# GpSimd adds up g over the pixels and scales the kept y in a two-layer 1x1 convolution kernel

## The chip, the cores and the metric

The kernel runs on one core of a Trainium2 chip. The metric is the device time of one execution in microseconds, lower is better. A core has TensorE (PE: matrix products into PSUM; its weight loads stand apart as PEld), VectorE (DVE), ScalarE (ACT), GpSimd (POOL) and SyncE (SP), which here issues every DMA. Each engine runs its own instruction stream in order and waits for the others at semaphores. GpSimd works on SBUF only.

## The reference: what is computed

Inputs: x of 32 samples, 256 channels, 56 x 56 = 3136 pixels, f32. Layer 0 turns the channels by u, clips, quantises to 8 bits with a step taken over all samples, and turns back. Layer 1 is an attention over covariances:

```python
# layer 0, im = relu(x) as [256, 32*3136]
p = clip(u.T @ (im - mean), -cv, cv)
q = round((p - dmin) * scale) / scale + dmin      # dmin, scale per row over all samples
y = u @ q;  y = y - mean(y) + mean(im)
# layer 1, per sample
h = relu(bn(w_conv1 @ y));  g = relu(bn(w_dr @ h + b_dr))         # 256 and 128 channels
gc = g - mean over pixels(g);  cov = gc @ gc.T / 3136             # 128 x 128
r = sum_h w_row[c, j, h] * bn(cov)[c, h] + b_row
out = y * sigmoid(w_fc @ r + b_fc)
```

So cov needs the sum of products g g^T over the pixels of a sample, and for its centring the sum s of g over the pixels: cov is proportional to g g^T - s s^T / 3136.

## The kernel before

There are three stages. The first (to about 563 us) computes p for all samples, keeps 4 samples in SBUF (`p_res`) and writes 28 to HBM (`p0_dram`); in it GpSimd does the low halves of x (L310, `xl`). The second (to about 770 us) reads them back to sum the quantised values, prepares the weights, and makes y of 3 of the samples ahead of time (`MADE`, the kept y, which stays in `p_res`). The third does the rest and is what the change touches.

In the third stage a sample is a phase of `CH` = 7 steps s = 0 to 6, each with a chunk of pixels: widths 512 (four times), 384, 384 and 320, that is 4, 4, 4, 4, 3, 3, 3 tiles of 128 pixels (the last has 64). `phases()` runs 34 phases, and `HEAD` = 3 pairs of them and the last ones are written out while the middle is a loop. The steps are a software pipeline written out by hand: in step s of a phase

- VectorE quantises (L1227) and converts to f16 (`convert`, L1220, semaphore `q_converted`) the chunk two steps ahead (`LEAD`),
- TensorE makes z of chunk s (`wide`, L1090), ScalarE turns it into h (`h32`, L1160) and its f16 high half (`hh`, L1165), VectorE makes the low half (`hl`, L1249, `low_half_of_h`),
- TensorE makes d of chunk s - 1 (`reduced`, L1018), pixels in partitions; VectorE turns it into g with max(d, bias) in `g32` (L1261, `rectified_g`, semaphore `d_read`); `g32` is one buffer for all chunks,
- ScalarE makes the high half of g of chunk s - 2 in `gg` (L1152), VectorE the low half (L1271, `low_half_of_g`, semaphore `g_split`), and TensorE adds to the covariance in `cov_ps` (`covariance`),
- TensorE makes y of the chunk 11 steps back, i.e. 4 steps into the phase after (`outputs`, L1067, `Y_LAG` = 4), and ScalarE scales it by the attention into the output buffer (L1204). For samples whose y was kept (`made`, the first three) nothing is multiplied; ScalarE scales one half (L1198) and VectorE the other (L1351) in 4 of the 7 steps.

`has_no_y` is true in the phases before y of a chunk is made by TensorE. Each tile of `gg` holds 128 columns high half, 128 low half and two columns of 1.0. So `covariance` issues two matmuls per tile: L1000 gives high x high, high x low and the high half's sum (257 columns), L1003 adds the low half's sum (one column, with weights of its own). After the last chunk, at s == 1 of the next phase, VectorE (`sums_of_covariance`) copies the cross term to `hl_sb` (L1279), makes `dg`, the diagonal of -s/M (L1280), copies s to `s_sb` (L1282) and adds the two parts in `a_sb` (L1284). At s == 2 TensorE's `spread` transposes `hl_sb` as an ordinary matmul (L1030) and spreads s over all partitions (L1031); VectorE puts cov together (L1289, L1293) and multiplies by the row weights (L1297), at s == 3 by the last weights (`weighted`, L1308 and L1312); TensorE's `logits` (L1078) and ScalarE's sigmoid follow at s == 4.

In a phase with y, VectorE's order in a step is: quantise, convert, low half of g (at s == 1 low half of g stands ahead of the quantisation), the sums of the covariance, low half of h, rectified g. Without y it is low half of g, convert, rectified g, low half of h, sums, scaling of kept y. SyncE issues the loads of chunks and one store per sample; for kept samples the store waits on `made_scaled`. GpSimd has no program in the third stage.

## Time and profile before

| | |
|---|---|
| median of 3 runs | 1863.67 us (1863.25 to 1864.05) |
| the profiled execution | 1863.55 us, span 1861.5 us |
| TensorE busy | 1695.1 us (91%), mean granted clock 0.954 |
| VectorE busy | 1571.5 us (84%) |
| ScalarE busy | 1481.1 us (80%) |
| GpSimd busy | 460.5 us (25%), all of it before 560 us |

The span goes from the first to the last instruction of the profiled execution; its time holds 2.05 us around it. A row of a group of instructions has line, engine, operation, what is written <- what is read, shape and count, then busy us and mean ns of one, then the idle time before them and what ended it. In rows in order of time the first number is the start in us, the second the duration. Matmuls are pipelined: the time that one costs is the distance of two starts, not its duration.

### The profile page before, as it was taken

The numbers are of one execution on the slowest core, as the hardware profiler recorded it, in microseconds if no ns is written. First come the engines' busy times: TensorE is split into PE (matmuls) and PEld (weight loads), VectorE is DVE, ScalarE is ACT, GpSimd is POOL, SyncE is SP. The second block draws the span as 40 slices with busy tenths as digits, with TensorE's granted clock in tenths as the row PEclk, the third lists the DMA queues.
The fourth block names the chain that finished last, engine by engine and source line by source line (L and its number), as shares of the span: only waits on it lengthen the run. The fifth ranks groups of instructions, "written<-read, shape, count | busy, mean of one in ns | idle before, by whom it ended". The sixth has DMA issues, their size and how long they took to land.

```text
span 1861.5 us, 40140 instructions
## 1 busy us (share of the span) xinstructions
PE 1695.1 (91%) x13394; PEld 1315.0 (71%) x13394; DVE 1571.5 (84%) x2887; ACT 1481.1 (80%) x2257; POOL 460.5 (25%) x136
## 2 busy tenths in 40 slices
PE   7999999999993235588999999999999999999999
PEld 8999999999992012366576666666666766767665
DVE  6888888888887889788988888888888888888886
ACT  7777777777778997788878788888788787887886
POOL 7888888888880000000000000000000000000000
PEclk9999999999996557699999999999999999999999
DMA  9998998998999999405546455455464464554535
GB/s 334 374 376 303 373 373 307 373 367 312 372 356 402 430 430 429 196 1 220 174 162 236 164 186 209 164 211 186 156 234 168 169 230 158 196 199 166 214 140 208
DMA packets 141137, 477.38 MB, mean 256 GB/s; under 512 B 10657, under 2 KB 33569, under 8 KB 126369
## 3 DMA queue, kind: packets, MB, share of 16 engines
q1 hardware_dynamic: 141088, 476.75, 69.4%
q8 instruction: 28, 0.46, 0.1%
q14 instruction: 21, 0.16, 0.0%
HBM read 284.04 MB, written 192.68 MB: 256 GB/s over the span
## 4 chain that ended last, share of the span: by engine, by line
PE 51%; DVE 1%; issue 0%; ACT 0%; DVEq 0%; ACTq 0%
PE y_ps L1067 16%; PE z_ps L1090 16%; PE d_ps L1018 12%; PE cov_ps L1000 5%; PE ch_ps L1078 1%; PE ch_ps L1031 0%; PE ch_ps L1030 0%; DVE hl L1249 0%; PE y_ps L1047 0%; DVE q L1227 0%; DVE g L1261 0%; PE cov_ps L1003 0%; DVE gg L1271 0%; PE z_ps L1047 0%; DVE p_res L1351 0%
## 5 line engine op out<-in xcount | busy, mean ns | idle before, releaser
L310 POOL TENSOR_TENSOR xl<-early,xh 128x1568 fp32r<-128x1568 f32 x128 | 459.6, 3591 | 96.6 <-ACT xh L265 96.6
L1090 PE MATMUL z_ps<-qr,wh 128*128 128x512 f16 (+1 forms) x880 | 307.4, 352 | 1.3 <-ACT h L1160 1.3
L1090 PE MATMUL z_ps<-qr,wl 128*128 128x512 f16 (+1 forms) x880 | 307.7, 353 | 0.0
L1249 DVE TENSOR_TENSOR hl<-h,hh 128x1024 f16<-128x1024 f32 (+2 forms) x224 | 243.8, 1089 | 75.0 <-ACT hh L1165 74.8
L265 ACT ACTIVATE xh<-early 128x1568 fp32r<-128x1568 f32 x128 | 194.2, 1517 | 139.4 <-PE pp L327 139.3
L1018 PE MATMUL d_ps<-vh,hh 128*128 128x128 f16 x1600 | 280.1, 219 | 4.7 <-DVE hl L1249 4.6
L1018 PE MATMUL d_ps<-vl,hh 128*128 128x128 f16 x1600 | 279.8, 219 | 0.0
L1018 PE MATMUL d_ps<-vh,hl 128*128 128x128 f16 x1600 | 279.8, 219 | 0.0
L327 PE MATMUL pp<-xh,uh 128*128 128x392 f32 x1024 | 267.2, 342 | 9.3 <-ACT xh L265 9.3
L1160 ACT ACTIVATE h<-z_ps,sb_h 128x512 f32<-128x512 f32 (+1 forms) x442 | 260.2, 625 | 19.4 <-PE z_ps L1090 11.6
L1067 PE MATMUL y_ps<-qr,udh 128*128 128x512 f16 (+2 forms) x784 | 274.1, 353 | 0.0
L1067 PE MATMUL y_ps<-qr,udl 128*128 128x512 f16 (+2 forms) x784 | 273.8, 352 | 0.0
L327 PE MATMUL pp<-xh,ul 128*128 128x392 f32 x1024 | 266.3, 341 | 0.0
L1204 ACT ACTIVATE p_res<-y_ps,att_cy 128x512 f32<-128x512 f32 x392 | 260.4, 713 | 6.5 <-ACT att_cy L1180 5.0
L1152 ACT ACTIVATE gg<-g 128x512 f16<-128x512 f32 (+1 forms) x224 | 130.5, 583 | 159.2 <-DVE g L1261 159.2
L368 DVE TENSOR_REDUCE pmin<-pp 128x784 f32 (+1 forms) x256 | 248.3, 970 | 0.0
L1165 ACT ACTIVATE hh<-h 128x1024 f16<-128x1024 f32 (+2 forms) x224 | 212.8, 950 | 7.1
L259 ACT ACTIVATE early<-early 128x784 f32<-128x784 f32 x256 | 215.3, 843 | 3.8 <-DMA early<-in_x_dram 3.8
L327 PE MATMUL pp<-xl,uh 128*128 128x392 f32 x1024 | 204.5, 341 | 0.0
L327 PEld LDWEIGHTS pp<-xh,uh 128*128 128x128 f32 x1024 | 188.5, 188 | 9.3 <-issue 9.3
L327 PEld LDWEIGHTS pp<-xh,ul 128*128 128x128 f32 x1024 | 188.8, 189 | 0.0
L327 PEld LDWEIGHTS pp<-xl,uh 128*128 128x128 f32 x1024 | 185.1, 188 | 0.0
(211 smaller groups left out, 3014.9 us busy)
## 6 DMA issues: line engine op xcount, KB each, us to landing
early<-in_x_dram SPq DMA_DIRECT2D x128, 784.0 KB, 6.8
out_dram<-p_res SPq DMA_DIRECT2D x30, 3136.0 KB, 10.2
early<-p_scratch SPq DMA_DIRECT2D x42, 1568.0 KB, 12.7
p_res<-p_scratch SPq DMA_DIRECT2D x112, 512.0 KB, 4.3
p_scratch<-early SPq DMA_DIRECT2D x56, 784.0 KB, 7.7
p_scratch<-late SPq DMA_DIRECT2D x56, 784.0 KB, 7.8
p_res<-p_scratch SPq DMA_DIRECT2D x56, 384.0 KB, 3.2
late_tile<-p_scratch SPq DMA_DIRECT2D x13, 1568.0 KB, 12.8
```

Source lines behind the costliest of these rows:

```text
L259: last = nc.scalar.activation(xs[:, k, m], xs[:, k, m], ACT.Relu, accum_out=xsum[:, m, bass.ds(g, 1)])
L265: nc.scalar.activation(xh[:, k % 2], xs[:, k], ACT.Copy).then_inc(high_done, 1)
L310: nc.gpsimd.tensor_tensor(xl[:, k % 2], xs[:, k], xh[:, k % 2].bitcast(F32), ALU.subtract).then_inc(split_done, 1)
L327: last = nc.tensor.matmul(pp[:, k % 2, m, c, 0:SC], lhs, rhs[:, c * SC:(c + 1) * SC], start=first and n == 0, stop=final and n == len(part ...
L368: nc.vector.tensor_reduce(pmin[:, m, bass.ds(g, 1)], p_psum(k, m), AX_XY, ALU.min).then_inc(psum_read, 1)
L1018: last = nc.tensor.matmul(d_ps[:, par, t], lhs, rhs, start=n == 0, stop=n == len(parts) - 1)
L1067: last = nc.tensor.matmul(y_ps[:, m, 0:widths[c]], part[:, k, m * P:(m + 1) * P], qr[:, slot, k, columns(c)], start=k == 0 and part is udh ...
L1090: last = nc.tensor.matmul(z_bank(r2, a, s)[:, m, 0:w], part[:, k, m * P:(m + 1) * P], qr[:, a, k, columns(s)], start=k == 0 and part is wh ...
L1160: nc.scalar.activation(h32[:, par, m, 0:w], z_bank(r2, a, s)[:, m, 0:w], ACT.Relu, bias=sb_h[:, m:m + 1]).then_inc(z_read, 1)
L1165: nc.scalar.activation(hh[:, par, :, 0:w], h32[:, par, :, 0:w], ACT.Copy).then_inc(hh_done, 1)
L1204: nc.scalar.activation(yo[:, slot, m, columns(c)], y_ps[:, m, 0:widths[c]], ACT.Identity, scale=att_cy[:, m, 0:1], bias=att_cy[:, m, 1:2]) ...
L1249: nc.vector.tensor_tensor(hl[:, par, :, 0:w], h32[:, par, :, 0:w], hh[:, par, :, 0:w], ALU.subtract).then_inc(h_split, 1)
```

## The change

GpSimd gets a program in the third stage. For each chunk it adds `g32` to running sums over the tiles (`tile_sums`), folds them to one tile and adds the last chunk's tiles (`pixel_sums`). Where the step has y and a conversion it first waits for that conversion. `rectified_g` waits until `g32` has been added (`g_added`). The columns of ones leave `gg`; `covariance` has one matmul of 256 columns per tile. `spread` uses a transpose, spreads `pixel_sums`, and has a new one-column matmul for s. `dg`, its semaphore and the copies of s from `cov_ps` go; the order of the two additions to `a_sb` is swapped. The scaling of the kept y's second half moves from VectorE to GpSimd. The diff, cut to its core:

```diff
-            gg = cb("gg", [P, 2, G, 2 * P + 2], F16)
+            gg = cb("gg", [P, 2, G, 2 * P], F16)
+            tile_sums = cb("tile_sums", [P, G, P])
+            pixel_sums = cb("pixel_sums", [P, P])
+            zeros = cb("zeros", [P, G, P])
...
-                            nc.tensor.matmul(cov_ps[:, 0:2 * P + 1], gg[0:q, par, t, 0:P],
-                                             gg[0:q, par, t, 0:2 * P + 1], start=c == 0 and t == 0,
-                                             stop=False)
-                            last = nc.tensor.matmul(cov_ps[:, 2 * P:2 * P + 1], gg[0:q, par, t, P:2 * P],
-                                                    gg[0:q, par, t, 2 * P:2 * P + 1], start=False, stop=end)
+                            last = nc.tensor.matmul(cov_ps[:, 0:2 * P], gg[0:q, par, t, 0:P], gg[0:q, par, t],
+                                                    start=c == 0 and t == 0, stop=end)
...
-                        pe.wait_ge(diag_done, n)
                         pe.wait_ge(hl_copied, n)
+                        pe.wait_ge(pixels_summed, n)
...
-                        nc.tensor.matmul(ch_ps[:, 0:P], hl_sb[:], ident[:], start=True, stop=True)
-                        nc.tensor.matmul(ch_ps[:, P:2 * P], ones[:], dg[:], start=True,
+                        nc.tensor.transpose(ch_ps[:, 0:P], hl_sb[:], ident[:])
+                        nc.tensor.matmul(ch_ps[:, P:2 * P], ones[:], pixel_sums[:], start=True, stop=True)
+                        nc.tensor.matmul(ch_ps[:, 2 * P + K:2 * P + K + 1], pixel_sums[:], ones[:, 0:1], start=True,
                                          stop=True).then_inc(spread_done, 1)
...
-                nc.vector.memset(gg[:], 1.0).then_inc(gg_set, 1)
+                nc.vector.memset(zeros[:], 0.0).then_inc(zeros_set, 1)
...
                         wait_from(dve, g_split, g - 1)
+                        wait_from(dve, g_added, g - 1)
...
-                        nc.vector.tensor_scalar(dg[:], ident[:], cov_ps[:, 2 * P:2 * P + 1], -1.0 / M, ALU.mult,
-                                                ALU.mult).then_inc(diag_done, 1)
-                        nc.vector.tensor_copy(s_sb[:], cov_ps[:, 2 * P:2 * P + 1])
...
+                        nc.vector.tensor_scalar(s_sb[:], ch_ps[:, 2 * P + K:2 * P + K + 1], -1.0 / M, None,
+                                                ALU.mult).then_inc(s_read, 1)
...
-                            if has(r2, a, s, CH + Y_LAG) and vector_scales(s):
-                                o, slot, c = output_chunk(r2, a, s)
-                                kept = kept_y(o, c)[:, 1]
-                                dve.wait_ge(attb_done, o // CH + 1)
-                                nc.vector.tensor_scalar(kept, kept, att_cy[:, 1, 0:1], att_cy[:, 1, 1:2], ALU.mult,
-                                                        ALU.add).then_inc(made_scaled, 1)
...
+            @block.gpsimd
+            def _(pool):
+                pool.wait_ge(zeros_set, 1)
...
+                        pool.wait_ge(attb_done, o // CH + 1)
+                        nc.gpsimd.tensor_scalar(kept, kept, att_cy[:, 1, 0:1], att_cy[:, 1, 1:2], ALU.mult,
+                                                ALU.add).then_inc(made_scaled, 1)
...
+                    for s in range(CH):
+                        add_pixels(r2, a, s)
+                        scale_kept(r2, a, s)
...
+                    pool.wait_ge(d_read, g - 1)
+                    if has(r2, a, s, -LEAD) and not has_no_y(r2, a, s):
+                        pool.wait_ge(q_converted, g + 1)
+                    if c == 0:
+                        nc.gpsimd.tensor_tensor(tile_sums[:], zeros[:], g32[:], ALU.add).then_inc(g_added, 1)
+                    elif c < CH - 1:
+
+                        pool.wait_ge(g_added, g - 2)
+                        nc.gpsimd.tensor_tensor(tile_sums[:, 0:full], tile_sums[:, 0:full], g32[:, 0:full],
+                                                ALU.add).then_inc(g_added, 1)
+                    if c == CH - 2:
+
+                        pool.wait_ge(g_added, g - 1)
+                        nc.gpsimd.tensor_tensor(tile_sums[:, 0:2], tile_sums[:, 0:2], tile_sums[:, 2:4],
+                                                ALU.add).then_inc(tiles_folded, 1)
...
+                        nc.gpsimd.tensor_tensor(pixel_sums[:], tile_sums[:, 0], tile_sums[:, 1],
+                                                ALU.add).then_inc(tiles_folded, 1)
+                    if c == CH - 1:
+                        for t in range(full):
+                            pool.wait_ge(tiles_folded, FOLDS * (n - 1) + 2 + t)
+                            nc.gpsimd.tensor_tensor(pixel_sums[:], pixel_sums[:], g32[:, t],
+                                                    ALU.add).then_inc(tiles_folded, 1)
+                        pool.wait_ge(tiles_folded, FOLDS * n)
+                        nc.gpsimd.tensor_tensor(pixel_sums[0:rest], pixel_sums[0:rest], g32[0:rest, full],
+                                                ALU.add).then_inc(g_added, 1)
+                        pool.wait_ge(g_added, g - 1)
+                        pool.sem_inc(pixels_summed, 1)
```

## Rows read from the trace of the kernel before

**Rows 1.** The page: busy time of each engine, and the chain that ended last.

```profile
PE 1695.1 (91%) x13394; PEld 1315.0 (71%) x13394; DVE 1571.5 (84%) x2887; ACT 1481.1 (80%) x2257; POOL 460.5 (25%) x136
...
PE 51%; DVE 1%; issue 0%; ACT 0%; DVEq 0%; ACTq 0%
```

**Rows 2.** Stretches of the third stage: start:end, length, each engine's busy us, clock, DMA.

```profile
832.00:860.00 28.00, 24.77 (x264) 17.59 (x264) 24.55 (x52) 24.81 (x43) 0.00 (x0) 1.00 0.50 196
921.00:1601.00 680.00, 680.00 (x6396) 465.45 (x6395) 590.98 (x1219) 555.69 (x919) 0.00 (x0) 1.00 0.54 189
```

**Rows 3.** Groups by line, 921 to 1601 us: count, busy us, mean ns.

```profile
L1003 PE MATMUL cov_ps<-gg 128*128 128x1 f16 (+1 forms) x500 | 73.8, 167 | 0.0
```

**Rows 4.** Who waited for whom, 921 to 1601 us: total, times, longest.

```profile
DVE hl L1249 <- ACT hh L1165: 52.8, 60, 1.3
DVE gg L1271 <- ACT gg L1152: 12.6, 20, 0.7
...
PEld cov_ps L1000 <- DVE gg L1271: 8.0, 20, 0.4
```

**Rows 5.** TensorE in time: start us, duration us, line; four tiles of the covariance.

```profile
1171.03 0.27 PE L1000 MATMUL cov_ps<-gg 128*128 128x257 f16 x1
1171.14 0.17 PE L1003 MATMUL cov_ps<-gg 128*128 128x1 f16 x1
1171.17 0.27 PE L1000 MATMUL cov_ps<-gg 128*128 128x257 f16 x1
...
1171.56 0.17 PE L1003 MATMUL cov_ps<-gg 128*128 128x1 f16 x1
1171.59 0.38 PE L1090 MATMUL z_ps<-qr,wh 128*128 128x512 f16 x1
```

**Rows 6.** TensorE in time: spread() at s == 2, and the logits.

```profile
1167.95 0.38 PE L1030 MATMUL ch_ps<-ident,hl_sb 128*128 128x128 f32 x2
1168.17 0.39 PE L1031 MATMUL ch_ps<-dg,ones 128*128 128x128 f32 x2
...
1179.32 0.50 PE L1078 MATMUL ch_ps<-ones,weighted 128*128 128x1 f32 x4
1179.68 0.22 PE L1018 MATMUL d_ps<-vh,hh 128*128 128x128 f16 x1
```

**Rows 7.** TensorE in time: transposes at the start of the second stage.

```profile
565.38 0.38 PE L497 MATMUL wdr_ps<-ident,wdr_sb 128*128 128x128 f32 x2
565.60 1.84 PE L502 MATMUL wfc_ps<-ident,wfc_sb 128*128 128x128 f32 x8
```

**Rows 8.** VectorE in time: the sums of the covariance at s == 1 and 2.

```profile
1164.60 0.28 DVE L1279 COPY hl_sb<-cov_ps 128x128 f32<-128x128 f32 x1
1164.80 0.28 DVE L1280 TENSOR_SCALAR dg<-ident,cov_ps 128x128 f32<-128x128 f32 x1
1164.99 0.15 DVE L1282 COPY s_sb<-cov_ps 128x1 f32<-128x1 f32 x1
1165.06 0.28 DVE L1284 TENSOR_TENSOR a_sb<-cov_ps,hl_sb 128x128 f32<-128x128 f32 x1
1165.26 1.22 DVE L1249 TENSOR_TENSOR hl<-h,hh 128x1024 f16<-128x1024 f32 x1
...
1169.10 0.34 DVE L1289 SCALAR_TENSOR_TENSOR a_sb<-ch_ps,s_sb,a_sb 128x128 f32<-128x128 f32 x1
...
1169.81 0.29 DVE L1297 SCALAR_TENSOR_TENSOR prod<-wr,cov_sb 128x128 f32<-128x128 f32 x1
```

**Rows 9.** Groups by line and shape, 610 to 1861 us: the kept y.

```profile
L1351 DVE TENSOR_SCALAR p_res<-p_res,att_cy 128x512 f32<-128x512 f32 x12 | 6.5, 542 | 1.0 <-ACT att_cy L1180 1.0
```

**Rows 10.** The page's costliest groups: GpSimd's only large one (busy, mean ns).

```profile
L310 POOL TENSOR_TENSOR xl<-early,xh 128x1568 fp32r<-128x1568 f32 x128 | 459.6, 3591 | 96.6 <-ACT xh L265 96.6
```

**Rows 11.** One line of the first stage: durations in ns, least, median, most.

```profile
L368 DVE TENSOR_REDUCE pmin<-pp x256: 968/970/975, 15.7 to 563.1; 128x784 f32 x124, 128x1 f32<-128x784 f32 x4
```

**Rows 12.** Groups by line and shape: the quantisation of the second stage.

```profile
L675 DVE TENSOR_SCALAR qt<-early,lo,qa 128x3136 uint8<-128x3136 f32 x32 | 61.0, 1910 | 17.1 <-DMA early<-p_scratch 17.0
```

More of the change, by code:

```diff
@@ L804, in layer_kernel @@
         gh_done, g_split, cov_done, cov_read = sem("gh_done"), sem("g_split"), sem("cov_done"), sem("cov_read")
-        hl_copied, diag_done, spread_done = sem("hl_copied"), sem("diag_done"), sem("spread_done")
+        hl_copied, spread_done, s_read = sem("hl_copied"), sem("spread_done"), sem("s_read")
+        g_added, tiles_folded, pixels_summed = sem("g_added"), sem("tiles_folded"), sem("pixels_summed")
         cov_centred, r_summed, r_done = sem("cov_centred"), sem("r_summed"), sem("r_done")
@@ L828, in layer_kernel @@
             s_sb = cb("s_sb", [P, 1])
-            dg = cb("dg", [P, P])
             cov_sb = cb("cov_sb", [P, P])
@@ L891, in has_no_y, with pool_scales, scaled_by_pool @@
                 return not has(r2, a, s, CH + Y_LAG) or made(output_chunk(r2, a, s)[0])
-            def vector_scales(s):
+            def pool_scales(s):
                 return not 1 <= s <= 3
-            def scaled_by_vector(chunks):
-                return sum(vector_scales((c + Y_LAG) % CH) for c in range(chunks))
+            def scaled_by_pool(chunks):
+                return sum(pool_scales((c + Y_LAG) % CH) for c in range(chunks))
             def kept_y(o, c):
@@ L918, in final @@
                 return isinstance(o, int) and o >= FINAL
+            FOLDS = 2 + widths[CH - 1] // P
+            assert G == 4 and widths[CH - 1] % P > 0
             final_ps = [y_ps, z_ps, d_ps.rearrange("p m g c -> p m (g c)")]
@@ L937, in store @@
                     if isinstance(n, int) and n < MADE:
-                        sp.wait_ge(made_scaled, scaled_by_vector(CH * n + end))
+                        sp.wait_ge(made_scaled, scaled_by_pool(CH * n + end))
                         source = p_res[:, ORDER[n], :, part]
@@ L1147, in phase @@
                             act.wait_ge(d_read, g - 1)
-                            if isinstance(r2, int) and r2 == 0:
-                                act.wait_ge(gg_set, 1)
                             wait_from(act, cov_done, g - 3)
@@ L1194, in phase @@
                             if made(o):
-                                own = 1 if vector_scales(s) else K
+                                own = 1 if pool_scales(s) else K
                                 for m in range(own):
@@ L1366, in _, with scale_kept, phase, add_pixels @@
                 phases(dve, phase)
+            @block.gpsimd
+            def _(pool):
+                pool.wait_ge(zeros_set, 1)
+                def scale_kept(r2, a, s):
+                    if has(r2, a, s, CH + Y_LAG) and has_no_y(r2, a, s) and pool_scales(s):
+                        o, slot, c = output_chunk(r2, a, s)
+                        kept = kept_y(o, c)[:, 1]
+                        pool.wait_ge(attb_done, o // CH + 1)
+                        nc.gpsimd.tensor_scalar(kept, kept, att_cy[:, 1, 0:1], att_cy[:, 1, 1:2], ALU.mult,
+                                                ALU.add).then_inc(made_scaled, 1)
+                def phase(r2, a):
+                    for s in range(CH):
+                        add_pixels(r2, a, s)
+                        scale_kept(r2, a, s)
+                def add_pixels(r2, a, s):
+                    n = 2 * r2 + a
+                    if not has(r2, a, s, 2):
+                        return
+                    g, c = first_chunk(r2, a) + s, (s - 2) % CH
+                    full, rest = widths[c] // P, widths[c] % P
+                    pool.wait_ge(d_read, g - 1)
[11 more added lines that the diff above has]
+                                                ALU.add).then_inc(tiles_folded, 1)
+                        pool.wait_ge(tiles_folded, FOLDS * (n - 1) + 1)
+                        wait_from(pool, spread_done, n - 1)
+                        nc.gpsimd.tensor_tensor(pixel_sums[:], tile_sums[:, 0], tile_sums[:, 1],
[10 more added lines that the diff above has]
+                        pool.sem_inc(pixels_summed, 1)
+                phases(pool, phase)
```

13 lines of the change are left out of this document (7 added, 6 removed).

## The prediction

> **What bounds the kernel now.** I read the page first: TensorE is busy for 91% of the span, VectorE for 84%, and the chain that ended last runs mostly through TensorE [rows 1]. Then the stretches: from 921 to 1601 us TensorE is busy for all 680 us, at a granted clock of 1.00 (2.4 GHz), VectorE for 591 of them, and GpSimd not at all [rows 2]. 500 one-column matmuls fall into that stretch [rows 3], 25 for a sample, so it holds 20 samples of 34.0 us each, all of it TensorE's. Such samples are those with matmuls for y beside them: they begin 4 chunks after sample 4 has begun, so some 27.4 of the 32. In the samples before, TensorE has idle time (24.8 of 28 us busy) and VectorE is nearly as full (24.6 of 28) [rows 2].
>
> VectorE is close behind in the long stretch too. It waits 52.8 us for ScalarE before `hl` (L1249) and 12.6 us before `gg` (L1271) [rows 4]: 2.64 and 0.63 us for each sample. Only the first is room: the wait before `gg` is a chain (`d_ps`, g, its high half, its low half, L1000) in which VectorE stands between two waits at s == 1, and TensorE already loses a little there (8.0 us of waits of its weight loads in 20 samples, 0.4 each, some of it hidden) [rows 4]. So VectorE needs 34.0 - 2.64 = 31.4 us of each sample's 34.0.
>
> **What TensorE loses.** Four tiles of the covariance take from 1171.03 to 1171.59, 0.14 us a tile, of which the 257-column matmul has 0.11 and the one-column matmul with its own weight load 0.03 [rows 5]. Without the latter: 25 x 0.0325 = 0.81 us for each sample. The transposition of `hl_sb` was a matmul of two f32 instructions, 0.22 us (1167.95 to 1168.17) [rows 6]; two real transposes in the second stage stand as two instructions in 0.22 us (565.38 to 565.60) [rows 7], so 0.11 us less (0 to 0.22, should a transpose cost as much as a matmul or nothing). The spreading matmul stays. The new column of s is an f32 matmul with one column; two such calls (L1078) take 0.36 us [rows 6], so it adds 0.18 us. At s == 1 the covariance in front of the chain above becomes 0.1 us shorter (three tiles) while the chain does not, so about 0.1 us comes back as a wait. Sum: 0.81 + 0.11 - 0.18 - 0.10 = 0.64 us for each sample. Over 27.4 samples that is 17.5 us, if nothing else becomes late.
>
> **What VectorE loses.** `dg` (0.20 us to the next start) and the copy of s (0.07) go [rows 8]; a [128, 1] scaling from PSUM comes, about 0.1 with its wait, so VectorE saves 0.17 us for each sample and needs 31.2. The 12 scalings of kept y, 0.54 us each [rows 9], leave it in samples 1 to 4: 6.5 us, in a region where both engines have gaps, so I take 3 to 5 us of gain. The memset of `gg` before the first sample becomes a shorter one of `zeros`; ScalarE's first pass over z stands beside it, so I count nothing, and at most a microsecond if that cover were thin.
>
> **What GpSimd gets.** Its one comparable instruction is the f32 subtraction of the first stage, 3591 ns for 1568 elements, or 2.29 ns an element [rows 10]. Shorter ones may have a fixed part that this row hides; I keep that as an upper bound of some 0.3 us each. Then an add over 512 columns takes 1.17 us, over 384 0.88, over 256 0.59, over 128 0.29. A sample has four, two, one (the fold) and four of these (one over 64 partitions): 8.1 us, 9 to 11 with hand-overs. GpSimd is idle here, so its own time costs nothing. What matters is who waits. Rectified g (L1261) now waits for `g_added`, because `g32` has one buffer; behind it in VectorE's order are the next quantisation, conversion and low half of g, behind those ScalarE's high half (L1152) and TensorE's covariance. The add waits for the conversion, and so it must fit between that and L1261, where VectorE runs the low half of g and of h; at s == 1, with the small sums in the place of g's half, that is 1164.60 to about 1166.4, 1.8 us [rows 8]. Alone, each add fits, and so does the chain of three at s == 1. SyncE's stores and ScalarE's attention of samples 1 to 4 wait for GpSimd's scalings; these come after at most 1.2 us of adding in a phase of 28 / 7 = 4 us, so they are hidden.
>
> **The unknown price: two engines at SBUF.** No row shows GpSimd at work beside a VectorE instruction that takes two operands from SBUF. In the first stage VectorE reads PSUM beside it, and its reductions take 968 to 975 ns whatever GpSimd does [rows 11]; those have one operand, and not in SBUF. Behind the conversion everything that VectorE does, but for the small sums from PSUM, has two operands in SBUF: `gg`, `hl`, `prod`, `weighted`. That VectorE can draw on more than one stream from SBUF shows in the second stage: L675 takes 1910 ns for 3136 elements [rows 12], 0.61 ns each, where the reduction from PSUM takes 970 for 784 [rows 11], 1.24 each. One bound is therefore nothing at all. The other is that the two take turns. Then VectorE waits in each sample for
> - the adds of chunks 1, 2 and 3 in full, 3 x 1.17 = 3.51 us;
> - that of chunk 0 less the 0.71 us of sums from PSUM beside it (1169.10 to 1169.81 [rows 8]): 0.46;
> - those of chunks 4 and 5, 2 x 0.88 = 1.76; the fold less the 0.47 of L1261 beside it, 0.12; the add of two tiles, 0.29;
> - the three last adds, 0.87, less 0.40 for `hl_sb` and `a_sb` beside them [rows 8]: 0.47.
>
> Together 6.6 us. The need becomes 31.2 + 6.6 = 37.8 us a sample, against 33.4 for TensorE. The point from which it decides is 33.4 - 31.2 = 2.2 us, a third of the 6.6: anything above a third of taking turns makes VectorE the bound, and 2.8 us (31.2 + 2.8 = 34.0) makes the kernel slower. That small share is why I forecast slower. As its value I take turns with the operand streams only: VectorE's instructions overlap by some 0.08 us with the next, and a duration holds a fixed part at either end, so each of seven hand-overs costs about 0.17 us less than a full duration: 6.6 - 1.2 = 5.4 us, 36.6 us a sample.
>
> The Trainium skill ("SBUF — State Buffer", section "Who interferes with whom") says that a VectorE instruction with two SBUF inputs contends with a GpSimd instruction that reads SBUF, and that whoever starts first holds the shared ports for the whole instruction. By that rule the sum is the upper bound above; no run so far shows it.
>
> **Forecast.** Taking turns in the main: (36.6 - 34.0) x 27.4 = 71 us. In the head, where VectorE has 3.5 us of 28 to spare and no wait for the conversion holds the adds back, the same 5.4 us less 3.5 is 2 us for each of 4.5 samples, 9 us, against the 3 to 5 us of the scalings: +5. So 1861.5 + 71 + 5 = 1937.5 us of span, and with the 2.05 us around it (1863.55 - 1861.5) about 1940. The profiled execution took 1863.55, the median of the three runs is 1863.67, so no correction. Within the case: from half of the 6.6 (34.5 us a sample: 1880) to all of it (37.8: 1861.5 + 104 + 9 + 2 = 1977).
>
> **Rivals.**
> 1. The engines don't hinder each other. Then TensorE stays the bound and its saving shows: 1863.5 - 17.5 - 4 = 1842. For it: the adds start behind the fast conversions and the span to L1261 is long enough. Against it: nothing in the rows, but they don't test it. It decides below a third of taking turns.
> 2. A mild slowdown, between a third and a half: VectorE and TensorE share the bound, the gain is eaten: 1850 to 1880. For it: VectorE's 2.64 us of waits before `hl` lie exactly where the adds run.
> 3. The change does not do what it says on TensorE: the weight load behind the one-column matmul stays exposed, so that the 0.03 us a tile are not won. Then TensorE gains nothing and only the new column counts: 1863 + 5 = 1868 without contention. Against it: the one-column matmul starts as soon as the wide one has streamed (1171.03 to 1171.14 [rows 5]), so a load of this size is already hidden beside a wide matmul.
>
> **Chances.** Forecast 0.55, rival 1 0.30, rival 2 0.12, rival 3 0.03. About 0.2%, or 4 us, is what a measurement of this kernel can tell from no change. Faster: rival 1 and a part of rival 2, 0.35. Same: 0.05. Slower: 0.60. The range has to reach across to rival 1, since that holds more than 2 in 10: 1838 to 1985. The forecast's own range is 1880 to 1985.
>
> **What would show it.** GpSimd should show 3520 elements' worth of adds a sample; the group of L1003 is gone and L1000 steps by 0.11 us. If the forecast holds, L1249, L1271, L1297 and L1312 have longer durations or idle time in front of them, with g of L1261 waiting for GpSimd, TensorE's busy share falls below 1 in the middle stretch, and the sample's period is 35 to 38 us. If rival 1 holds, the period is 33.4 us, VectorE's durations are as before, and its wait before `hl` shrinks only by the shorter period. GpSimd adds of 512 columns well above 1.5 us would mean that it is the one that waits. The prediction is wrong if VectorE's instructions keep their durations beside the adds, or if adds are so long by themselves that L1261 waits without any contention.

## The result and the profile after

The changed kernel takes 1953.6 us (1952.56 to 1954.81, 4 runs) against 1863.86 us for the kernel before: a ratio of 1.048, with an interval of 1.0462 to 1.0499. That is 90 us slower; about 1940 was forecast, 1880 to 1985 as the forecast's own range. The profiled execution took 1954.34 us, its span 1952.6.

From the page of the changed kernel: busy time of each engine and the chain that ended last.

```profile
PE 1703.2 (87%) x12626; PEld 1289.9 (66%) x12626; DVE 1664.9 (85%) x2843; ACT 1471.4 (75%) x2257; POOL 908.4 (47%) x500
...
DVE 24%; issue 11%; ACT 10%; PE 5%; POOL 3%; DVEq 1%; ACTq 0%; POOLq 0%
```

TensorE issues 768 fewer matmuls and is busy for 87% instead of 91%. VectorE went from 1571.5 to 1664.9 us. The chain was 51% TensorE in [rows 1]; now VectorE has the largest share, "issue" and ScalarE follow, and no engine holds it. The long stretch of [rows 2]:

```profile
921.00:1601.00 680.00, 634.33 (x5454) 415.14 (x5455) 598.20 (x1103) 506.23 (x850) 244.18 (x202) 1.00 0.50 177
```

TensorE is no longer busy for all 680 us, at the same granted clock of 1.00. A sample's length can be read from ScalarE's sigmoid at s == 4, once per sample: over samples 6 to 28 the distance is 34.06 us before and 36.96 after. The long stretch now holds 18.4 samples. VectorE is busy for 598.20 / 18.4 = 32.5 us of each, where it was busy for 590.98 / 20 = 29.5 [rows 2]. Which of its instructions became longer is in the groups by line and shape (921 to 1601 us):

```profile
L1251 DVE TENSOR_TENSOR hl<-h,hh 128x1024 f16<-128x1024 f32 x72 | 89.5, 1244 | 12.0 <-ACT hh L1167 12.0
L1229 DVE TENSOR_SCALAR q<-p_res,lo,qa 128x512 uint8<-128x512 f32 x150 | 74.2, 534 | 0.0
L1251 DVE TENSOR_TENSOR hl<-h,hh 128x768 f16<-128x768 f32 x38 | 54.2, 1428 | 19.8 <-ACT hh L1167 19.8
...
L1274 DVE TENSOR_TENSOR gg<-g,gg 128x512 f16<-128x512 f32 x74 | 50.6, 683 | 0.0
L1264 DVE SCALAR_TENSOR_TENSOR g<-d_ps,late 128x512 f32<-128x512 f32 x73 | 49.9, 683 | 17.5 <-POOL pixel_sums L1414 17.5
...
L1251 DVE TENSOR_TENSOR hl<-h,hh 128x640 f16<-128x640 f32 x19 | 29.2, 1535 | 0.2
...
L1311 DVE TENSOR_SCALAR weighted<-late,r 128x256 f32<-128x256 f32 x18 | 24.5, 1362 | 0.0
L1300 DVE SCALAR_TENSOR_TENSOR prod<-wr,cov_sb 128x128 f32<-128x128 f32 x72 | 22.2, 359 | 0.6
```

From the same view of the kernel before:

```profile
L1249 DVE TENSOR_TENSOR hl<-h,hh 128x1024 f16<-128x1024 f32 x80 | 97.7, 1221 | 23.1 <-ACT hh L1165 23.1
...
L1249 DVE TENSOR_TENSOR hl<-h,hh 128x768 f16<-128x768 f32 x40 | 38.3, 958 | 29.7 <-ACT hh L1165 29.7
...
L1297 DVE SCALAR_TENSOR_TENSOR prod<-wr,cov_sb 128x128 f32<-128x128 f32 x80 | 18.6, 287 | 0.7
L1249 DVE TENSOR_TENSOR hl<-h,hh 128x640 f16<-128x640 f32 x20 | 16.5, 825 | 0.1
...
L1308 DVE TENSOR_SCALAR weighted<-late,r 128x256 f32<-128x256 f32 x20 | 6.9, 347 | 0.0
```

The low half of h is longer at three widths (1221 to 1244, 958 to 1428, 825 to 1535 ns), the first weighting four times as long (347 to 1362), `prod` 287 to 359. The quantisation (534), the low half of g (683) and rectified g (683) are unchanged. VectorE does no more work than before, so it seems to stand still inside those instructions; the experiments test that. GpSimd in the same stretch, then the waits, of which the first is TensorE's for VectorE:

```profile
L1396 POOL TENSOR_TENSOR tile_sums<-tile_sums,g 128x512 f32<-128x512 f32 x56 | 92.2, 1646 | 234.1 <-DVE qr L1222 234.1
...
L1401 POOL TENSOR_TENSOR tile_sums<-tile_sums 128x256 f32<-128x256 f32 x18 | 28.7, 1592 | 1.4
```

```profile
PE cov_ps L1006 <- DVE gg L1274: 36.8, 53, 1.0
DVE hl L1251 <- ACT hh L1167: 31.8, 55, 0.7
DVE g L1264 <- POOL pixel_sums L1414: 17.5, 18, 1.0
```

### The profile page after: what moved, and what is told of

Its sections match the earlier page's. It is cut to its first block, busy times and chain, and to the rows that moved or that the text cites. A ratio compares the mean times of both kernels' runs of the same rounds, so it can differ in the third digit from the quotient of the medians.

```text
span 1952.6 us, 39434 instructions
## 1 busy us (share of the span) xinstructions
PE 1703.2 (87%) x12626; PEld 1289.9 (66%) x12626; DVE 1664.9 (85%) x2843; ACT 1471.4 (75%) x2257; POOL 908.4 (47%) x500
## 4 chain that ended last, share of the span: by engine, by line
DVE 24%; issue 11%; ACT 10%; PE 5%; POOL 3%; DVEq 1%; ACTq 0%; POOLq 0%
DVE q L1229 5%; DVE hl L1251 4%; DVE g L1264 4%; ACT h L1162 4%; DVE gg L1274 3%; ACT hh L1167 2%; POOL pixel_sums L1411 2%; DVE qr L1222 2%; PE y_ps L1071 2%; DVE weighted L1311 2%; DVE prod L1300 2%; DVE weighted L1315 1%; ACT gg L1154 1%; PE z_ps L1094 1%; PE d_ps L1021 1%
## 5 line engine op out<-in xcount | busy, mean ns | idle before, releaser
L1396 POOL TENSOR_TENSOR tile_sums<-tile_sums,g 128x512 f32<-128x512 f32 (+1 forms) x160 | 242.2, 1514 | 541.1 <-DVE qr L1222 506.9
L1251 DVE TENSOR_TENSOR hl<-h,hh 128x1024 f16<-128x1024 f32 (+2 forms) x224 | 290.6, 1297 | 51.3 <-ACT hh L1167 51.0
L1162 ACT ACTIVATE h<-z_ps,sb_h 128x512 f32<-128x512 f32 (+1 forms) x442 | 253.5, 623 | 6.7 <-DVE sb_h L1242 5.0
L1006 PE MATMUL cov_ps<-gg 128*128 128x256 f16 (+1 forms) x800 | 128.7, 275 | 77.0 <-DVE gg L1274 76.1
```

Source lines behind the costliest of these rows:

```text
L1162: nc.scalar.activation(h32[:, par, m, 0:w], z_bank(r2, a, s)[:, m, 0:w], ACT.Relu, bias=sb_h[:, m:m + 1]).then_inc(z_read, 1)
L1251: nc.vector.tensor_tensor(hl[:, par, :, 0:w], h32[:, par, :, 0:w], hh[:, par, :, 0:w], ALU.subtract).then_inc(h_split, 1)
L1396: nc.gpsimd.tensor_tensor(tile_sums[:, 0:full], tile_sums[:, 0:full], g32[:, 0:full], ALU.add).then_inc(g_added, 1)
```

## The experiments

Each kernel ran beside the kernel before on the same chip; ratios are against that. "Period" is the distance of the sigmoids over samples 6 to 28. Two theories stood at the start. Theory A: GpSimd and VectorE hinder each other when both use SBUF, and the one that starts second stands still. Theory B: the adds are merely long, and VectorE waits for `g_added`.

**1. No adds: is everything else in the change a gain?** GpSimd's adds and the wait for `g_added` are out, and with them the sum of g.

```diff
-                        wait_from(dve, g_added, g - 1)
...
+                nc.gpsimd.memset(pixel_sums[:], 1.0).then_inc(tiles_folded, 1)
...
-                        nc.gpsimd.tensor_tensor(tile_sums[:, 0:full], tile_sums[:, 0:full], g32[:, 0:full],
-                                                ALU.add).then_inc(g_added, 1)
```

> The changed kernel without its adds: the sum of g is left out (a tile of ones stands in its place, so the centring of the covariance is not that of the reference), and rectified g waits for no add. TensorE's lighter covariance, the new spread and the scalings on GpSimd stay. Both theories (the ports at SBUF; the handshake over the one buffer g32) put the whole loss on the adds, so both expect TensorE to be the bound again: 1863.5 - 17.5 - 4 = 1842 us, 1838 to 1847, a period of 33.4 us a sample. Should it stay above 1855, the transposes, the new column or the scalings cost something that neither counts.

Measured: 1850.95 us, 0.9928 (0.9911 to 0.9944), period 33.71. The rest of the change is a gain of 0.35 us a sample; the adds cost 36.96 - 33.71 = 3.25 us a sample. The 1838 to 1847 us that I expected were missed: TensorE's saving is about half of what the prediction said (see below).

**2. Writes only: does GpSimd's activity hinder, or its reading?** Each add over several tiles became three memsets of its size (`write_only`, whose body is shown first), one of them into a scratch buffer, and each add over one tile a single memset, all behind the same waits; VectorE's wait for `g_added` is kept.

```diff
+                    nc.gpsimd.memset(tile_sums[:, 0:t], 0.0)
+                    nc.gpsimd.memset(zeros[:, 0:t], 0.0)
+                    nc.gpsimd.memset(scratch[:, 0:t], 0.0).then_inc(done, 1)
...
-                        nc.gpsimd.tensor_tensor(tile_sums[:, 0:full], tile_sums[:, 0:full], g32[:, 0:full],
-                                                ALU.add).then_inc(g_added, 1)
+                        write_only(full, g_added)
```

> Each add is replaced by memsets, three in a row over as many columns (the folds and the last ones by one or three), with the same waits: GpSimd is busy at the same places for about as long (a memset of 128 columns takes 0.2 us, of 512 perhaps 0.6, so 1.5 to 1.8 us in place of 1.65), but reads nothing. The sum of g is left out. Theory A for the reading side: VectorE's instructions with two operands keep their durations of the kernel before, and only the handshake and a memset that runs into a quantisation cost something: 1842 to 1865 us. If writing hinders as much as reading does: 1930 or more.

Measured: 1853.29 us, 0.9939 (0.9922 to 0.9956), period 33.71, as without any work. Its groups by line and shape, 921 to 1601 us:

```profile
L1386 POOL MEMSET tile_sums<- 128x512 f32 x80 | 42.1, 526 | 280.5 <-DVE qr L1224 280.5
...
L1253 DVE TENSOR_TENSOR hl<-h,hh 128x640 f16<-128x640 f32 x20 | 16.5, 825 | 0.1
...
L1313 DVE TENSOR_SCALAR weighted<-late,r 128x256 f32<-128x256 f32 x20 | 7.4, 369 | 0.0
```

GpSimd is about as busy as with the adds for a chunk of four tiles (three memsets of some 0.53 us), yet `hl` is back at 958 and 825 ns. So what hinders `hl`, which has two operands in SBUF, is that GpSimd reads SBUF; writing it does not. For the weighting, which has one large operand, the mean of 369 ns hides something. Both engines in time, in one of the first samples and in the long stretch:

```profile
843.99 0.74 DVE L1313 TENSOR_SCALAR weighted<-late,r 128x256 f32<-128x256 f32 x1
844.05 0.53 POOL L1388 MEMSET scratch<- 128x512 f32 x1
...
1306.60 0.35 DVE L1313 TENSOR_SCALAR weighted<-late,r 128x256 f32<-128x256 f32 x1
1306.72 0.68 POOL L1387 MEMSET zeros<- 128x512 f32 x1
```

In the first three samples of the 32 the weighting takes 0.74 us, and so it does, within 0.03, in three later ones (935.47, 1778.36, 1812.12). In the others it keeps 0.35, and then, in the long stretch, the memset beside it takes 0.68 instead of 0.53. So writes and this one-operand instruction do stand in each other's way. Here it costs next to nothing, since GpSimd is mostly the one that stands still. The handshake is all there and costs 3.3 us in 20 samples when GpSimd's last instructions are short ones (205 ns). Theory B as the whole cause is out. Beside it, the Trainium skill ("SBUF — State Buffer", section "Who interferes with whom") says that a VectorE instruction with two SBUF inputs contends with a GpSimd instruction that reads SBUF and not with one that only writes it: both traces agree for `hl`, 1535 ns beside adds and 825 beside memsets.

**3. Adds apart: how much is the hindrance, how much the wait?** The adds run at the same times but read `zeros`, and VectorE doesn't wait for them.

```diff
-                        wait_from(dve, g_added, g - 1)
...
-                        nc.gpsimd.tensor_tensor(tile_sums[:, 0:full], tile_sums[:, 0:full], g32[:, 0:full],
+                        nc.gpsimd.tensor_tensor(tile_sums[:, 0:full], tile_sums[:, 0:full], zeros[:, 0:full],
```

> The same adds at the same places, but they read a tile of zeros where g32 stood, so the sum of g is left out and nothing in VectorE waits for them. Theory A (both engines want the second way into SBUF, and the one that starts second stands still): VectorE's hl, prod and the first weighted are as long as in the changed kernel, only the 0.97 us a sample that rectified g waited for GpSimd goes, 27.4 x 1 = 27 us: 1920 to 1935 us. Theory B (the handshake over g32 delays VectorE, durations grow only as a by-product): near 1842, at most 1855.

Measured: 1918.82 us, 1.0291 (1.0274 to 1.0308), period 35.77, just below the 1920 to 1935 us of theory A and far from the 1855 at most of theory B. The groups of VectorE:

```profile
L1251 DVE TENSOR_TENSOR hl<-h,hh 128x768 f16<-128x768 f32 x39 | 55.7, 1427 | 20.3 <-ACT hh L1167 20.3
...
L1251 DVE TENSOR_TENSOR hl<-h,hh 128x640 f16<-128x640 f32 x19 | 29.2, 1539 | 0.2
...
L1310 DVE TENSOR_SCALAR weighted<-late,r 128x256 f32<-128x256 f32 x19 | 26.0, 1366 | 0.0
```

These are the durations of the changed kernel; only `prod` is shorter (299 instead of 359 ns), beside a first add that reads nothing but `zeros` and takes 1416 ns instead of 1656. So 35.77 - 33.71 = 2.06 us a sample are lost with no wait for GpSimd at all. The other 36.96 - 35.77 = 1.19 go with the wait for `g_added` (0.97) and with the shorter `prod` (4 x 0.06 = 0.24).

**4. Half the adds: does it grow with their length?** All adds over 64 of each 128 columns.

```diff
-                        nc.gpsimd.tensor_tensor(tile_sums[:, 0:full], tile_sums[:, 0:full], g32[:, 0:full],
+                        nc.gpsimd.tensor_tensor(tile_sums[:, 0:full, 0:64], tile_sums[:, 0:full, 0:64], g32[:, 0:full, 0:64],
```

> The changed kernel with every add over 64 of the 128 columns of each tile (half of the sums of g is left out), same waits. The period was 33.71 us a sample without adds and 36.96 with them. If the loss goes with GpSimd's time, half of the 3.25 us stays: 35.3 us, about 1900 us. If an add costs only what it still has to do when VectorE's next two-operand instruction wants to start, then a half add (some 0.6 us behind the low half of g) ends inside the 0.5 us that VectorE waits for ScalarE at s == 4 and 5, costs 0.45 at weighted, 0.15 at s == 6, nothing at prod and half of the wait at s == 1: about 1.1 us, 34.8 us a sample, 1880 to 1888 us.

Measured: 1889.5 us, 1.0139 (1.0123 to 1.0154), period 35.03: 1.32 over no adds, 1.93 under full ones. Half the length costs 40%: `hl` of 768 elements is free of it (959 ns), that of 640 takes 1134, the weighting 820. The time lies just above the 1880 to 1888 us expected if an add costs only what is left of it when VectorE's next such instruction wants to start, and below the 1900 of a loss in proportion.

**5. At once: was waiting for the conversion the mistake?** The adds start as soon as g is there.

```diff
-                    if has(r2, a, s, -LEAD) and not has_no_y(r2, a, s):
-                        pool.wait_ge(q_converted, g + 1)
```

> The changed kernel without its wait for the conversion: an add starts as soon as g is there, beside the quantisation and the conversion. Theory A: a time of 1.65 us for two engines at one port has to be paid wherever it lies, now by the quantisation (L1229) and the conversion (L1222), whose durations grow, while hl and weighted shrink to 1.22 and 0.35; the low half of g comes later and with it the covariance: 1950 to 1990 us. Rival: only the place was bad, because behind the conversion the add lies in the loop g, its high half, hh, hl, g; then it is faster than 1953 by 20 us or more.

Measured: 1953.83 us, 1.0482 (1.0465 to 1.05), period 36.82: the same time, from other instructions. Groups of VectorE:

```profile
L1229 DVE TENSOR_SCALAR q<-p_res,lo,qa 128x512 uint8<-128x512 f32 x150 | 123.7, 867 | 0.0
...
L1229 DVE TENSOR_SCALAR q<-p_res,lo,qa 128x384 uint8<-128x384 f32 x72 | 65.4, 951 | 0.0
L1222 DVE TENSOR_SCALAR qr<-q 128x1024 f16<-128x1024 uint8 x75 | 57.8, 771 | 9.6 <-DVE q L1229 1.1
...
L1251 DVE TENSOR_TENSOR hl<-h,hh 128x768 f16<-128x768 f32 x38 | 36.2, 952 | 0.0
...
L1229 DVE TENSOR_SCALAR q<-p_res,lo,qa 128x320 uint8<-128x320 f32 x38 | 32.4, 893 | 0.0
```

Now `hl` is at its old 1217 (1024 elements) and 952 ns, and the quantisations take 867, 951 and 893 ns, where the same groups of the kernel before have 540, 472 and 440; the conversion takes 771 instead of 694. A quantisation has one large operand, in SBUF, so an add hinders more than the prediction's two-operand instructions. The same section of the Trainium skill as above names `tensor_scalar` among the operations that can enter a mode with both of VectorE's port pairs and then contend with GpSimd; this trace agrees, 867 ns instead of 540, and so does the weighting beside memsets in experiment 2. The wait for the conversion is not the cause of the loss, but it bought nothing either.

**6. Behind h: can the adds lie where nothing is hindered?** Rectified g reads PSUM and its second operand is a constant in SBUF; it kept 683 to 686 ns (512 columns) in every kernel so far. With two buffers for `g32`, the adds wait for the low half of h and start beside rectified g.

```diff
-            g32 = cb("g32", [P, G, P])
+            g32 = cb("g32", [P, 2, G, P])
...
-                        wait_from(dve, g_added, g - 1)
+                        wait_from(dve, g_added, g - 2)
...
-                    if has(r2, a, s, -LEAD) and not has_no_y(r2, a, s):
-                        pool.wait_ge(q_converted, g + 1)
+                    if exists(r2, a) and not has_no_y(r2, a, s):
+                        pool.wait_ge(h_split, g + 1)
```

> The changed kernel with two buffers of g32 and the adds started behind the low half of h instead of behind the conversion: rectified g no longer waits for the add of its own step, and the add's first 0.6 us lie beside L1264, which takes d from PSUM and only the bias from SBUF; the rest runs into the quantisation. Theory A: 0.6 us of each of seven adds is hidden and the waits of s == 1 go: 34.5 to 35.5 us a sample, 1875 to 1905 us. If L1264 hinders a reading GpSimd as well (it has one operand in SBUF), or is hindered: 36.5 and more, 1940 or above.

Measured: 1910.79 us, 1.0256 (1.024 to 1.0271), period 35.40: 43 us better than the change, still 48 worse than the kernel before beside it, and a little outside the 1875 to 1905 us that I expected. GpSimd's groups and TensorE in order of time:

```profile
L1397 POOL TENSOR_TENSOR tile_sums<-tile_sums,g 128x512 f32<-128x512 f32 x59 | 74.9, 1270 | 226.4 <-DVE hl L1251 226.4
L1397 POOL TENSOR_TENSOR tile_sums<-tile_sums,g 128x384 f32<-128x384 f32 x38 | 37.9, 999 | 125.6 <-DVE hl L1251 125.6
```

```profile
1332.60 0.32 PE L1033 MATMUL ch_ps<-ident,hl_sb 128*128 128x128 f32 x1 [0.93 <-POOLq L1418]
```

Beside rectified g the add takes 1270 ns, not 1646, and rectified g is unaffected. But an add outlasts rectified g (0.68 us) by 0.6 us and meets the quantisation behind it (512 columns: 824 ns instead of 540). And what I had not costed: the last adds of a sample now end so late that at s == 2 TensorE waits up to 0.93 us for `pixels_summed` (L1418) before it can spread.

**7. Room: does more work on VectorE fit into its wait for ScalarE?** No adds; VectorE itself gets a memset of 512 columns behind each conversion, ahead of the wait before `hl`.

```diff
                             convert(a if s + LEAD < CH else 1 - a, c, part)
+                            if not has_no_y(r2, a, s):
+                                nc.vector.memset(tile_sums[:], 0.0)
```

> The kernel without adds (the first run, 33.71 us a sample, the sum of g left out) with a memset of 512 columns on VectorE behind each conversion: 7 x 0.53 = 3.7 us of VectorE time a sample that touches no second operand and no GpSimd, about as much as the adds cost it (3.0 us in durations and 0.97 us of waiting). It tests the step of the prediction that took VectorE's 2.64 us of waits before hl as room. If they are room, the period is 33.7 - 2.44 + 3.7 = 35.0 us, 1887 us. If most of them come from ScalarE being full at s == 4, 5 and 0, they stay while VectorE gets later: 1.8 us of waits remain as in the changed kernel, 36.8 us a sample, 1935 to 1950 us.

Measured: 1892.85 us, 1.0159 (1.0143 to 1.0175), period 35.30. The waits of this kernel, 921 to 1601 us:

```profile
DVE hl L1251 <- ACT hh L1167: 15.6, 40, 0.7
```

Seven memsets add some 0.47 us each, 3.3 in all. The wait before `hl` fell from 48.8 / 20.2 = 2.4 us a sample (no adds) to 15.6 / 19.3 = 0.8, and the period rose by 1.6. So the wait is room for work that lies ahead of it; the time is close to the 1887 us expected in that case, not to the 1935 to 1950 of a wait that stays.

**8. Without GpSimd: where is TensorE's gain to be had?** The kernel before, with s from the high halves alone: the one-column matmul (L1003) goes, nothing comes. What is left out is the low halves' part of s. It was run twice, the second time beside a version that also has the transposition of the change.

```diff
-                            nc.tensor.matmul(cov_ps[:, 0:2 * P + 1], gg[0:q, par, t, 0:P],
+                            last = nc.tensor.matmul(cov_ps[:, 0:2 * P + 1], gg[0:q, par, t, 0:P],
...
-                                             stop=False)
-                            last = nc.tensor.matmul(cov_ps[:, 2 * P:2 * P + 1], gg[0:q, par, t, P:2 * P],
-                                                    gg[0:q, par, t, 2 * P:2 * P + 1], start=False, stop=end)
+                                             stop=end)
```

> The kernel before without the one-column matmul L1003 and its weight load; s is then the sum of the high halves of g alone, the low half's sum is left out. It measures TensorE's term by itself. By the prediction: 25 x 0.0325 = 0.81 us a sample less 0.1 at s == 1, 27.4 x 0.7 = 19 us and some in the head: 1842 to 1845 us. By the first run (the covariance without it saved 22 x 0.031 = 0.68 us, but at s == 1 nothing, and 0.2 us came back at s == 5, where TensorE's y waits for ScalarE behind the attention): 0.45 us a sample, 12 to 15 us: 1849 to 1852.

> The kernel before without L1003 once more, beside the one with the transpose on the same chip: 0.994 of before, 1851 to 1854 us; both theories of the transpose need it as their base.

Measured: 1852.76 us, 0.9944 (0.993 to 0.9957), period 33.65; again: 1851.7, 0.9934 (0.9921 to 0.9948). With the transposition:

```diff
-                        nc.tensor.matmul(ch_ps[:, 0:P], hl_sb[:], ident[:], start=True, stop=True)
+                        nc.tensor.transpose(ch_ps[:, 0:P], hl_sb[:], ident[:])
```

> The version that the runs point to: the kernel before without L1003 (s from the high halves alone) and with the transpose in spread in place of the matmul of two instructions. The transpose alone is 0.11 us a sample: 27.4 x 0.11 = 3 us below the same kernel without it, 1849 to 1850 us, unless the waits at s == 1 and s == 5 take it back: then 1852 as without it.

Measured: 1851.1 us, 0.993 (0.9917 to 0.9944), period 33.66. This version and the one without the transposition are the fastest that still form s, 12 us under the kernel before, with no work on GpSimd in the third stage. The transposition takes 0.11 us less on TensorE and the period does not move; the two versions can't be told apart.

**9. The scalings alone.** The kernel before, with the kept y's second half scaled by GpSimd.

```diff
-                                nc.vector.tensor_scalar(kept, kept, att_cy[:, 1, 0:1], att_cy[:, 1, 1:2], ALU.mult,
-                                                        ALU.add).then_inc(made_scaled, 1)
...
+                            nc.gpsimd.tensor_scalar(kept, kept, att_cy[:, 1, 0:1], att_cy[:, 1, 1:2], ALU.mult,
+                                                    ALU.add).then_inc(made_scaled, 1)
```

> The kernel before with one part of the change alone: the 12 scalings of the kept y's second half on GpSimd. By the prediction's term 3 to 5 us come off in the head: 1859 to 1861 us. By what the first runs showed (with the scalings on GpSimd and no adds the head's samples shrank from 28.2 to 27.6 us, part of it by the lighter covariance) it is 0 to 2 us, 1862 to 1864. A scaling that takes 1.37 us on GpSimd against 0.54 on VectorE also holds the ports, so a loss of 1 to 2 us is possible.

Measured: 1862.58 us, 0.9998 (0.9989 to 1.0007), 11 runs. A scaling takes 1132 ns on GpSimd instead of 542 [rows 9]; the periods of the first samples go from 28.2 to 27.8 us, and at the last sigmoid 1.0 us is left of it (1848.84 against 1849.82). No gain that can be measured.

## Why the prediction was right, step by step

**The mechanism, right.** It said that the adds and VectorE's two-operand instructions take turns at SBUF. Experiments 1 to 3 show it. Of the four lines that it named, `hl` (now L1251) is longer, `prod` (L1300) a little, the low half of g (L1274) and the later weightings (L1315) are not; the first weighting (L1311), which it counted among those with two operands, grew most, and has a single large one. "Two operands" was too narrow. The changed kernel in order of time at s == 3, VectorE first, then GpSimd:

```profile
1321.53 0.68 DVE L1274 TENSOR_TENSOR gg<-g,gg 128x512 f16<-128x512 f32 x1
1322.13 1.36 DVE L1311 TENSOR_SCALAR weighted<-late,r 128x256 f32<-128x256 f32 x1
```

```profile
1321.69 1.65 POOL L1396 TENSOR_TENSOR tile_sums<-tile_sums,g 128x512 f32<-128x512 f32 x1 [4.30 <-DVE qr L1222]
```

The low half of g starts at 1321.53, 0.16 us ahead of the add, and has its usual 0.68 us; the add is 1.65 us long and not the 1.27 of experiment 6. The weighting starts at 1322.13, when the add has begun, and is 1.36 us long instead of 0.35; it ends 0.15 us behind the add. Whoever has begun goes first, and the other stands still. The prediction had named an add of 512 columns well above 1.5 us as a sign that GpSimd is the one that waits: with 1.65 us it does wait too, first behind the low half of g. In all its adds take 244.18 / 18.4 = 13.3 us a sample, where the prediction had 8.1, or 9 to 11 with hand-overs.

**The size for each add.** Each is compared with its term in the prediction's list, with the prediction's 0.17 for a hand-over taken off:
- s == 3 (chunk 1): the weighting lost 1.02 us. Forecast 1.17 - 0.17 = 1.00.
- s == 4 and 5 (chunks 2 and 3): `hl` of 768 elements lost 0.47 each, not 1.00. This term was off. `hl` waits 0.5 to 0.6 us for ScalarE there anyway, and the add runs meanwhile (second row below).
- s == 6 (chunk 4): `hl` of 640 lost 0.71. Forecast 0.88 - 0.17 = 0.71.
- s == 0 (chunk 5 and the fold): 0.1 in `hl`. Forecast 0.88 + 0.12 + 0.29 - 0.17 = 1.12, the other large miss. The same cover (first row below): `hl` has waited 0.63 us for ScalarE, and when it starts at 1306.14 the add of chunk 5 (1305.13 to 1306.38) is nearly over; then `hl` is ahead and the fold stands still (1.59 us), not VectorE.
- s == 2 (chunk 0): 0.29 in four `prod`. Forecast 0.46 - 0.17.
- s == 1 (the last adds): rectified g waits 17.5 / 18 = 0.97 us for `pixel_sums`. Forecast 0.47 - 0.17 = 0.30 of turns.

`hl` at s == 0 and at s == 4, in order of time:

```profile
1306.14 1.32 DVE L1251 TENSOR_TENSOR hl<-h,hh 128x1024 f16<-128x1024 f32 x1 [0.63 <-ACT hh L1167]
...
1329.30 1.37 DVE L1251 TENSOR_TENSOR hl<-h,hh 128x768 f16<-128x768 f32 x1 [0.57 <-ACT hh L1167]
```

At s == 1, VectorE and then GpSimd:

```profile
1311.26 1.25 DVE L1251 TENSOR_TENSOR hl<-h,hh 128x1024 f16<-128x1024 f32 x1
1313.48 0.69 DVE L1264 SCALAR_TENSOR_TENSOR g<-d_ps,late 128x512 f32<-128x512 f32 x1 [0.97 <-POOL pixel_sums L1414]
```

```profile
1310.98 1.85 POOL L1411 TENSOR_TENSOR pixel_sums<-pixel_sums,g 128x128 f32<-128x128 f32 x2 [2.40 <-DVE qr L1222]
1312.90 0.45 POOL L1414 TENSOR_TENSOR pixel_sums<-pixel_sums,g 64x128 f32<-64x128 f32 x1
```

`hl` has its 1.25 us from 1311.26, and the pair of adds beside it takes 1.85 us, where one alone takes 0.46; the last starts at 1312.90, and rectified g has to wait for it. The prediction let VectorE lose a turn here; it lost a handshake.

Together 0.1 + 1.0 + 0.9 + 0.7 + 0.3 + 1.0 = 4.0 us a sample; the prediction had 5.4.

**The room, wrong the other way.** It took the whole of the 2.64 us wait before `hl` [rows 4] for room: 31.2 + 5.4 = 36.6. In fact 31.8 / 18.4 = 1.73 us of that wait is still there. 31.2 + 4.0 + 1.73 = 36.9, the measured 36.96. Two misses of 1.4 and 1.7 us nearly cancelled, which is luck; the time was hit better than its parts. Where the wait stays can be read from all kernels with the same sum. L is what VectorE's instructions gained in length plus its waits for GpSimd, W the wait before `hl`, all for one sample; the reference is the kernel without adds (33.71 us, W 2.4). For "behind h", say, L is the three quantisations: 8 x 0.284 + 4 x 0.178 + 2 x 0.285 = 3.6.

| kernel | L | W | L - (2.4 - W) | period - 33.71 |
|---|---|---|---|---|
| after | 4.0 | 1.7 | 3.3 | 3.25 |
| adds apart | 2.8 | 1.7 | 2.1 | 2.06 |
| half the adds | 1.7 | 2.2 | 1.5 | 1.32 |
| behind h | 3.6 | 0.7 | 1.9 | 1.69 |
| at once | 6.1 | 0.0 | 3.7 | 3.11 |
| VectorE's memsets | 3.3 | 0.8 | 1.7 | 1.59 |

Where the lost time lies ahead of the wait (memsets, the quantisations of "at once" and "behind h"), W shrinks to 0.8 or less: it is room. Where most of it lies in `hl` itself or in the wait of rectified g (after, adds apart, half the adds), W stays at 1.7 to 2.2. The sum comes within 0.3 us of the period in five kernels and misses by 0.6 in "at once". ScalarE says why, in order of time in the changed kernel:

```profile
1326.82 0.63 ACT L1154 ACTIVATE gg<-g 128x512 f16<-128x512 f32 x1 [2.75 <-DVE g L1264]
...
1328.42 0.84 ACT L1167 ACTIVATE hh<-h 128x768 f16<-128x768 f32 x1
```

ScalarE waited 2.75 us for rectified g, then makes the high half of g, h and `hh`, and only then can `hl` start (1329.30). A longer `hl` makes the next g later, and with it the next `hh`: the wait moves along with the delay. That is read from the order of the rows and fits the table; no run has it alone.

**TensorE's saving, half of what was said.** 0.64 us a sample forecast, 0.35 measured (experiment 1), 0.41 with only L1003 gone (experiment 8). TensorE without adds, in order of time:

```profile
1157.57 0.60 PE L1006 MATMUL cov_ps<-gg 128*128 128x256 f16 x3
1158.10 0.34 PE L1071 MATMUL y_ps<-qr,udh 128*128 128x384 f16 x1
...
1162.48 0.27 PE L1033 MATMUL ch_ps<-ident,hl_sb 128*128 128x128 f32 x1
1162.59 0.39 PE L1034 MATMUL ch_ps<-pixel_sums,ones 128*128 128x128 f32 x2
1162.81 0.28 PE L1035 MATMUL ch_ps<-ones,pixel_sums 128*128 128x1 f32 x2
1162.95 0.32 PE L1071 MATMUL y_ps<-qr,udh 128*128 128x384 f16 x1
...
1165.59 0.60 PE L1006 MATMUL cov_ps<-gg 128*128 128x256 f16 x4
1166.03 0.38 PE L1094 MATMUL z_ps<-qr,wh 128*128 128x512 f16 x1
```

Four tiles go from 0.56 to 0.44 us (1165.59 to 1166.03), so 0.031 a tile as said. The transposition is one instruction of 0.11 us (1162.48 to 1162.59), as said. The column of s costs 0.14 (1162.81 to 1162.95), 0.18 said. But at s == 1 nothing is won: the three tiles wait for VectorE, and from the end of z at 1157.37 to y at 1158.10 it is 0.73 us, and 0.69 before. And at s == 5 y waits for ScalarE, behind the attention of s == 4, by the row below (0.2 us where I looked, 0.4 at most), a wait that the kernel before does not show. The sum is now 22 x 0.031 + 0.11 - 0.14 - 0.2 = 0.45 us, of which 0.35 shows; 0.1 stays open.

```profile
PEld y_ps L1071 <- ACT p_res L1206: 7.9, 19, 0.4
```

**The head.** It was to cost +2 us for each of 4.5 samples, less 3 to 5 for the scalings. The first sigmoid is 4.8 us later (824.41 against 819.62), the next two periods are 30.8 us instead of 28.2, and the fourth sigmoid, from which on samples have y beside them, is 14.6 us later (921.96 against 907.33). So the head lost 14.6 us where the sum has 5. The 3 to 5 us for the scalings were wrong (experiment 9): room on VectorE in the head is not time. Without them 9 would remain; why the period up to the fourth sigmoid grows by 4.6 us (31.3 to 35.9) stays open.

**The sum.** From the fourth sigmoid to the last the change loses 76.4 us, 2.8 for each of the 27.4 samples (forecast 71), and ahead of it 14.6 (forecast 5). So most of the 14 us by which the forecast was too low lie in the head. Of the rivals, "no hindrance" at 1842 would have been the kernel without adds, at 1851; the loss that it denied is there, 4.0 us a sample against the 2.8 from which it decides: 3.0 in durations and 1.0 in the wait for the last adds, which the prediction's sum did not have.

## What to carry to other kernels

An idle GpSimd is not free: while it reads SBUF, VectorE's instructions on SBUF operands stand still for about as long as what is left of the GpSimd instruction. At all three places in the step that were tried the adds cost 1.7 us a sample or more. So cost such a move by laying each of its instructions on VectorE's order of the step: beside an operand stream from PSUM or a wait for another engine it is cheap, beside `hl` or the quantisations it costs its length, and if VectorE waits for its result, as rectified g did, it costs a handshake as well. And first ask whether the work is needed: dropping the one-column matmul won 12 us, at the price of the low halves' part of s, where moving its work lost 90.

## What the runs showed of the hardware

- GpSimd's reading hinders a VectorE instruction with two operands in SBUF, its writing does not: `hl` of 640 elements took 1535 ns beside adds and 825 beside memsets. With one operand in SBUF writing can hinder too: the weighting took 1362 ns beside adds, and beside memsets 740 to 770 in six samples and 348 in the others, where in the long stretch the memset took 0.68 us instead of 0.53.
- The one that loses has a longer duration in the trace, and no wait: no row of the waits names it. I had looked for idle time too.
- It is not only about two operands: the quantisation, with one f32 operand in SBUF, went from 540 to 867 ns beside adds, the weighting, also with one large operand, from 347 to 1362. Rectified g, with PSUM as its first operand and a constant in SBUF as its second, kept its 683 ns beside adds that took 1270, the shortest mean of any kernel here.
- A GpSimd f32 add that nothing hinders takes 1270 ns for 512 columns, 999 for 384 and 456 for 128: 2.1 ns a column and 0.19 us fixed. The prediction had 2.29 ns and nothing fixed from [rows 10]; the two agree within 8% at 512.
- A real f32 transposition on TensorE is one instruction of 0.11 us; the matmul against the identity was two, 0.22 us [rows 6].
